# The second of two edge orders is put in place during an edge sum instead of in the sort

### What does this kernel compute?

```python
x = x + L0_gnn(layernorm(x), stack([src, dst]))      # row = src, col = dst
    # twice: agg = segment_sum(x[col], row); deg = max(segment_sum(1, row), 1)
    #        x = silu(layernorm((x + agg / deg) @ W.T + b) * g + beta)
x = x + moe_ffn(layernorm(x))                         # 8 experts, top 2
x = x + L1_gnn(layernorm(x), src, dst, edge_weight)
    # agg = segment_sum(edge_weight * x[src], dst)
    # x = gelu(layernorm(x @ W_self.T + b_self + agg @ W_msg.T + b_msg) * gamma + beta)
x = x + half_ffn(layernorm(x))                        # top half of each block
```

### What was edited?

The sort still finds both orders, but puts only the first in place: one pair of one-hots a batch, with ScalarE doing the scaling by one field, GpSimd none, and four buffers in place of two. The second order's lane, column and record are kept in memory until sum1. There a new helper runs its 112 batches between the turns: VectorE makes column and lane one-hots after given turns, ScalarE scales (14 pieces a batch), TensorE multiplies two or three turns after the column one-hot was made, and ScalarE copies out each group and at the end loads 32 tiles of `xb`, which served as room, back from `h1`. The loops of TensorE and VectorE over the steps of sum1 are unrolled. sum1 no longer has the column of ones; gnn1 uses the degrees of gnn0.

```diff
-            with pool.Fori(0, LAYERS) as i:
-                for h in range(2):
-                    for b in range(BATCHES):
-                        slot, n, at = b % 2, PER * i + BATCHES * h + b, columns_at(i, h, b)
-                        pool.wait_ge(s_col[0], n + 1)
-                        nc.gpsimd.tensor_tensor(scaled(0, slot, 0), col_hot[0][slot], wide(edge_rec[0][:, at], GC),
-                                                ALU.mult).then_inc(s_value, 1)
...
             def whole(i, h):
-                at = bass.ds(2 * GC * i + GC * h, GC)
-                for k, out in enumerate((p.edge_local[:, at], p.rec1[:, :, at])):
-                    act.wait_ge(s_placed[k], 2 + PER * i + BATCHES * (h + 1))
-                    source = group_out[k][h].rearrange("p (f c) -> p f c", f=2) if k else group_out[k][h]
-                    nc.scalar.activation(out, source, ACT.Copy).then_inc(s_whole[k], 1)
+                act.wait_ge(s_placed, SLOTS + PER * i + BATCHES * (h + 1))
+                nc.scalar.activation(p.edge_local[:, bass.ds(2 * GC * i + GC * h, GC)], group_out[h],
+                                     ACT.Copy).then_inc(s_whole, 1)
             def weigh(i, h, b):
-                slot, n = b % 2, PER * i + BATCHES * h + b
-                act.wait_ge(s_col[1], n + 1)
+                slot, n = (BATCHES * h + b) % SLOTS, PER * i + BATCHES * h + b
+                act.wait_ge(s_col, n + 1)
+                act.wait_ge(s_placed, n + 1)
                 for j in range(BATCH):
                     at = bass.ds(2 * GC * i + GC * h + BATCH * b + j, 1)
-                    for f, value in enumerate((edge_rec[1], weight)):
-                        last = nc.scalar.activation(scaled(1, slot, f)[:, j, :], col_hot[1][slot][:, j, :], ACT.Copy,
-                                                    scale=value[:, at])
+                    last = nc.scalar.activation(values[slot][:, j, :], col_hot[slot][:, j, :], ACT.Copy,
+                                                scale=edge_rec[0][:, at])
                 last.then_inc(s_scaled, 1)
...
                     for h in range(2):
-                        for k in range(2):
-                            pe.wait_ge(s_whole[k], 2 * i + h + 1)
+                        pe.wait_ge(s_whole, 2 * i + h + 1)
                         for b in range(BATCHES):
-                            slot, n = b % 2, PER * i + BATCHES * h + b
-                            for k in range(2):
-                                pe.wait_ge(s_lane[k], n + 1)
-                                pe.wait_ge(s_scaled if k else s_value, n + 1)
-                                rhs = values[k][slot].rearrange("p (c m) -> p c m", c=BATCH)
-                                for j in range(BATCH):
-                                    mm = nc.tensor.matmul(group_out[k][h], lane_hot[k][slot][:, j, :], rhs[:, j, :],
-                                                          start=(b == 0 and j == 0),
-                                                          stop=(b == BATCHES - 1 and j == BATCH - 1))
-                                mm.then_inc(s_placed[k], 1)
+                            slot, n = (BATCHES * h + b) % SLOTS, PER * i + BATCHES * h + b
+                            pe.wait_ge(s_lane, n + 1)
+                            pe.wait_ge(s_scaled, n + 1)
+                            for j in range(BATCH):
+                                mm = nc.tensor.matmul(group_out[h], lane_hot[slot][:, j, :], values[slot][:, j, :],
+                                                      start=(b == 0 and j == 0),
+                                                      stop=(b == BATCHES - 1 and j == BATCH - 1))
+                            mm.then_inc(s_placed, 1)
...
+HOSTED = LAYERS * 2 * BATCHES
+HOT_SLOTS = 3
+BEHIND = 2
+def place_turns():
+    col = [m * 23 // 14 for m in range(HOSTED)]
+    lane = [(46 * m + 23) // 28 for m in range(HOSTED)]
+    return col, lane, [max(a, b) + BEHIND for a, b in zip(col, lane)]
+class HostedPlacing:
+    def __init__(self, p, ctx):
+        self.p = p
+        room = p.xb[:].rearrange("p t d -> p (t d)")
+        widths = HOT_SLOTS * [BATCH * P] + 2 * [BATCH * GC] + HOT_SLOTS * [2 * BATCH * GC]
...
+        self.lane, self.col = p.rec1[:, 0, :], p.rec1[:, 1, :]
+        self.fields = [p.edge_weight[:, EC:2 * EC], p.edge_weight[:, 0:EC]]
+    def make_columns(self, dve, m):
+        if m >= 2:
+            dve.wait_ge(self.s_scaled, m - 1)
+        at = self.col[:, BATCH * m:BATCH * (m + 1)].unsqueeze(2).to_broadcast([P, BATCH, GC])
+        numbers = self.p.chunk_no[:, 0:GC].unsqueeze(1).to_broadcast([P, BATCH, GC])
+        self.p.nc.vector.tensor_tensor(self.col_hot[m % 2], numbers, at, ALU.is_equal).then_inc(self.s_col, 1)
+    def make_lanes(self, dve, m):
+        if m >= HOT_SLOTS:
+            dve.wait_ge(self.s_placed, m - HOT_SLOTS + 1)
+        at = self.lane[:, BATCH * m:BATCH * (m + 1)].unsqueeze(2).to_broadcast([P, BATCH, P])
+        numbers = self.p.iota[:].unsqueeze(1).to_broadcast([P, BATCH, P])
+        self.p.nc.vector.tensor_tensor(self.lane_hot[m % HOT_SLOTS], numbers, at, ALU.is_equal).then_inc(self.s_lane, 1)
+    def place(self, pe, m):
+        group, b = divmod(m, BATCHES)
+        if b == 0 and group >= 2:
+            pe.wait_ge(self.s_whole, group - 1)
+        pe.wait_ge(self.s_lane, m + 1)
+        pe.wait_ge(self.s_scaled, m + 1)
+        for j in range(BATCH):
+            mm = self.p.nc.tensor.matmul(self.out[group % 2], self.lane_hot[m % HOT_SLOTS][:, j, :],
+                                         self.values[m % HOT_SLOTS][:, j, :, :].rearrange("p f m -> p (f m)"),
+                                         start=(b == 0 and j == 0), stop=(b == BATCHES - 1 and j == BATCH - 1))
+        mm.then_inc(self.s_placed, 1)
+    def act(self, act, h1):
+        p, nc = self.p, self.p.nc
+        def weigh(m):
+            act.wait_ge(self.s_col, m + 1)
+            if m >= HOT_SLOTS:
+                act.wait_ge(self.s_placed, m - HOT_SLOTS + 1)
+            for j in range(BATCH):
+                for f, field in enumerate(self.fields):
+                    last = nc.scalar.activation(self.values[m % HOT_SLOTS][:, j, f, :], self.col_hot[m % 2][:, j, :], ACT.Copy,
+                                                scale=field[:, BATCH * m + j:BATCH * m + j + 1])
+            last.then_inc(self.s_scaled, 1)
+        def whole(group):
+            act.wait_ge(self.s_placed, BATCHES * (group + 1))
+            nc.scalar.activation(p.rec1[:, :, GC * group:GC * (group + 1)],
+                                 self.out[group % 2].rearrange("p (f c) -> p f c", f=2), ACT.Copy).then_inc(self.s_whole, 1)
+        LATE = 1
+        for m in range(HOSTED):
+            weigh(m)
+            if m >= BATCHES and m % BATCHES == LATE:
+                whole(m // BATCHES - 1)
+        whole(SPLIT - 1)
+        act.wait_ge(self.s_placed, HOSTED)
+        act.dma_start(p.xb[:, 0:self.tiles_used, :], tiles(h1, 0, self.tiles_used)).then_inc(self.s_back, 16)
+        act.wait_ge(self.s_back, 16)
...
+def sum_over_edges(p, source, order, weighted, fresh, own=None, centre=(), hosts=False):
     nc, v = p.nc, p.nc.vector
     with ExitStack() as ctx:
-        cols = D if weighted else D + 1
+        counts_too = fresh and not weighted
+        cols = D + 1 if counts_too else D
...
         def over_steps(eng, step):
-            if own is None:
+            if hosted:
+                for i in range(STEPE):
+                    step(i, None)
+            elif own is None:
...
                 over_steps(act, step)
                 act.wait_ge(s_kept, NT)
+            if hosted:
+                hosted.act(act, source)
...
                     mm.then_inc(s_sum, 1)
+                    if hosted:
+                        for m, turn_of in enumerate(place_turns()[2]):
+                            if turn_of == QUARTERS * i + k:
+                                hosted.place(pe, m)
...
-            with dve.Fori(0, PIECES // PLAN) as g:
+            def step(g):
...
                     build(k % 2, PAIR * PLAN * g + (k + 2) * TURN, turn + 2)
+                    if hosted:
+                        for n, make in enumerate((hosted.make_columns, hosted.make_lanes)):
+                            for m, turn_of in enumerate(place_turns()[n]):
+                                if turn_of == QUARTERS * g + k:
+                                    make(dve, m)
+            if hosted:
+                for g in range(STEPE):
+                    step(g)
+            else:
+                with dve.Fori(0, STEPE) as g:
+                    step(g)
...
-def gnn_dense(p, wk, mean_of_edges, row_bias, gamma, beta, func, residual, copy, left=None, shift=True):
+def gnn_dense(p, wk, mean_of_edges, row_bias, gamma, beta, func, residual, copy, left=None, shift=True, counted=False):
...
-            if mean_of_edges:
+            if counted:
```

(73 more changed lines are left out.)

2 lines of the change are left out of this document (removed).

### What does the profiler show before the change?

How to read it: one execution, slowest core, us unless ns; L and a number is a source line. 1 busy time by engine, 2 the same in 40 slices (tenths; PEclk the granted TensorE clock), 3 DMA queues, 4 the chain that set the end, 5 groups by cost and what they waited for, 6 DMA issues and landing times. The chain is left out here.

```text
span 5750.4 us, 76765 instructions
## 1 busy us (share of the span) xinstructions
PE 4326.2 (75%) x20122; PEld 3542.2 (62%) x20123; DVE 3269.1 (57%) x7392; ACT 1074.1 (19%) x3201; POOL 2832.0 (49%) x2733
## 2 busy tenths in 40 slices
PE   6588888777777777777776099999818888887559
PEld 3388866555555555555665088888606666766447
DVE  8999975555555655555557011111158877877741
ACT  0377750000000400000005022222121000000612
POOL 0144447777776277777750600000165777776121
PEclk8899989999989999999998599999958999999769
DMA  4300013333332233333321221221152333333430
GB/s 164 64 1 1 1 32 97 101 103 101 102 99 81 81 97 101 103 101 102 99 83 39 89 97 64 93 88 60 53 180 81 104 104 104 104 104 97 151 96 17
DMA packets 251973, 494.44 MB, mean 86 GB/s; under 512 B 61558, under 2 KB 145185, under 8 KB 251841
## 3 DMA queue, kind: packets, MB, share of 16 engines
q0 software_dynamic: 125632, 344.11, 20.5%
q1 hardware_dynamic: 125120, 147.87, 7.9%
q10 hardware_dynamic: 1088, 1.05, 0.1%
HBM read 486.30 MB, written 90.68 MB: 100 GB/s over the span
## 5 line engine op out<-in xcount | busy, mean ns | idle before, releaser
L975 PE MATMUL sum_sums<-sum_got,sum_onehot 128*128 x9408 | 2253.8, 395 | 701.2 <-SPq L113 612.8
L975 PEld LDWEIGHTS sum_sums<-sum_got,sum_onehot 128*128 128x128 f32 x9408 | 1796.3, 196 | 1146.4 <-issue 899.4
L909 POOL DMA_INDIRECT sum_got<-xn,edge_row x1568 | 1541.4, 983 | 552.6 <-issue 476.1
L1172 DVE TENSOR_TENSOR acc<-acc,sum_sums 128x257 f32 (+1 forms) x2352 | 992.5, 422 | 1108.2 <-PE sum_sums L975 856.0
L909 POOL DMA_INDIRECT sum_got<-h,edge_row x784 | 788.2, 1005 | 352.1 <-issue 238.5
L1699 POOL DMA_INDIRECT moe_out_c_got<-moe_out,place_i x98 | 95.2, 972 | 880.9 <-PEq L1657 851.4
L254 POOL TENSOR_TENSOR acc<-acc,edge_row 128x686 f32<-128x686 f32 x112 | 230.8, 2061 | 552.3 <-DVE acc L497 552.3
L1134 DVE TENSOR_TENSOR sum_onehot<-iota,edge_local 128x1024 f32<-128x1024 f32 x396 | 482.9, 1220 | 7.3 <-PEq L2343 7.2
L1930 DVE TENSOR_TENSOR moe_f_y<-moe_f_ps_y,moe_b 128x256 f32<-128x256 f32 x112 | 42.2, 419 | 705.5 <-PE moe_f_ps_y L1865 705.5
L1360 ACT ACTIVATE gnn_g_flip<-gnn_g_psflip 128x256 f32<-128x256 f32 x147 | 54.5, 371 | 2055.4 <-PE gnn_g_psflip L1335 2055.1
L1129 DVE TENSOR_SCALAR sum_onehot<-iota,sum_now 128x128 f32<-128x128 f32 x1584 | 424.8, 359 | 7.5
(11 more groups left out here) (482 smaller groups left out, 4332.3 us busy)
## 6 DMA issues: line engine op xcount, KB each, us to landing
xb<-in_L_ffn_W SPq DMA_DIRECT2D x112, 1024.0 KB
sum_got<-xn,edge_row POOLq DMA_INDIRECT x1568
moe_in<-acc SPq DMA_DIRECT2D x28, 512.0 KB, 6.4
moe_f_xin<-moe_in SPq DMA_DIRECT2D x56, 256.0 KB
moe_out<-moe_f_y SPq DMA_DIRECT2D x56, 256.0 KB
xn<-xb SPq DMA_DIRECT2D x14, 896.0 KB, 8.0
sum_got<-h,edge_row POOLq DMA_INDIRECT x784
h<-xb SPq DMA_DIRECT2D x7, 896.0 KB, 4.1
```

What stands on the lines that cost most here:

```text
L909: pool.indirect_dma_start(got[:, c % SU, 0:D], None, source, bass.IndirectOffsetOnAxis(ap=p.edge_row[:, c:c + 1], axis=0)).then_inc(s_got[ ...
L975: mm = nc.tensor.matmul(sums[k % 2][j], onehot[:, ((k % 2) * HALF + j) * PAIR + r, :], pair[:, r, :], start=(r == 0), stop=(r == PAIR - 1))
L1172: v.tensor_tensor(a, a, sums[k % 2][j], ALU.add).then_inc(s_added[j], 1)
```

### How long did it take before?

| | us |
|---|---|
| median of the runs | 5750.05 |
| profiled execution, own time | 5752.18 |
| its span | 5750.4 |
| TensorE busy (share of the span) | 4326.2 (75%) |
| VectorE busy | 3269.1 (57%) |
| GpSimd busy | 2832.0 (49%) |
| ScalarE busy | 1074.1 (19%) |
| all fetches of the sums, GpSimd (sum0 and sum2, then sum1) | 1541.4 and 788.2 |

### What happened to the run time?

Run time went down by 4.1%.

The kernel after takes 5514.02 us (median of four runs, 5513.41 to 5518.80) against 5750.92 us for the kernel before on the same chip: a ratio of 0.9586 (95% interval 0.9571 to 0.9600), 237 us less. 5595 us was forecast, in a range of 5535 to 5655, so the gain was half as large again as forecast. The profiled execution after spans 5517.1 us.

A forecast was written before the change was run, and what follows sets the result against it. The prediction took ScalarE's scalings to bound the sort's placing, and fetches, then TensorE after the change, to bound sum1. 5750 - 235 (sort) + 80 (sum1) = 5595 us, range 5535 to 5655.

The forecast's parts named there:

- the price of ScalarE's scalings: Sort's placing: one scaling costs 0.364 us, so 14 take 5.1 us a batch and 7 take 2.55 us.
- 30 us for handing over and group ends: Sort's placing after: 10 us for handing over, 20 us for eight group ends where ScalarE waits for the last products.
- 315 us for the placing: Sort after the change: 112 batches at 2.55 us, 285 us, plus the 10 and 20 us extras.
- the 235 forecast: Sort: placing only the first order was to save 235 us, from 550 us to 315 us.
- 243 us: Sort before: records are put in place from about 243 to 793 us, a stretch of 550 us.
- ScalarE as the bound: Sort's placing: ScalarE bounds it at 5.1 us a batch before and still sets the pace at 2.55 us after.
- 80 us were forecast: sum1: growth of 80 us, made of 52 us of TensorE excess and 28 us for waits between turns.
- TensorE as the new bound: sum1: 307 us of moved products exceed the 255 us slack; 1040 us of products against 988 us of turns.
- the bound by 52 us: sum1: TensorE's 1040 us of products exceed today's 988 us of turns by 52 us.
- The scalings and the hosted products: sum1: ScalarE's 569 us fit beside the stage; TensorE's moved products, 307 us, were not all to fit the 255 us slack.
- The reload of 32 tiles: Tiles of xb: reloading them, dropping the 257th column and skipping one memset were worth a few us at most.

### Why was the prediction wrong?

The main cause of the measured gain of 237 us (5750.92 to 5514.02 us): with one order in place of two, the sort's placing of 112 batches fell from 557 to 237 us, and the sort by 318.5 us; slower fetches in sum1, which took over the second order, gave 86.6 us back.

- **The step that failed: the price of ScalarE's scalings, 0.364 us each.** The prediction multiplied the length of one scaling by the count, 7 x 0.364 = 2.55 us a batch after the change, and with 30 us for handing over and group ends got 315 us for the placing. Scalings overlap: they are 0.362 us long but begin every 0.268 us, so seven take 1.88 us, and 112 x (2.55 - 1.88) = 75 us. The placing took 237 us. That is 78 of the 83 us that the sort won beyond the 235 forecast, and the time came out 81 us under the forecast. Nearly all of the rest is the start of the placing before, which the prediction read as 243 us; VectorE's first test began at 237.16. The Trainium skill, "ScalarE: Activation LUTs", section "What ACT_TABLE_LOAD costs", says that back-to-back activations overlap by about 93 ns; the trace agrees, 0.362 - 0.268 = 0.094 us.
- **What bounded the sort before was VectorE, held up by GpSimd, and not ScalarE.** The prediction had ScalarE as the bound at 14 x 0.364 = 5.1 us a batch. That is 571 us for 112 batches, more than the 550 us that it read for the whole stretch. The 14 scalings take 3.8 us. VectorE ran its four tests a batch without a gap, one of them 2.00 us long in place of 0.87 because it began during GpSimd's multiplication. With half of ScalarE's scalings left out, the kernel before took only some 18 us less; with GpSimd's multiplication left out, the test fell to 0.87 us and the kernel took 72 us less. With GpSimd's multiplication put back into the kernel after, the test was at 2.00 us again and the time rose by some 84 us. So part of the gain came from a detail of the change that the prediction passed over: the first order's scaling moved from GpSimd to ScalarE. Only after the change does ScalarE set the pace, busy for 144 of 160 us.
- **sum1 grew by 86.6 us where 80 us were forecast, but by luck: the mechanism was another.** The prediction had TensorE as the new bound, 1040 us of products against 988 us of turns. TensorE was busy for 984 of 1117 us and idled 144 us for data; with six of seven hosted products left out the kernel took only 24 us less. The fetches stayed the bound: with the 0.30 us between them they fill the stage, and each took longer to issue, 1.116 us in place of 1.005. A fetch that begins while VectorE compares two inputs from SBUF stands until the comparison ends. The comparison by which each turn of sum1 makes its one-hots was there before the change and held the fetches for 784 x (1.005 - 0.945) = 47 us, as most fetches that began during it began near its end. The hosted work shifted it, and the hold rose to 784 x (1.116 - 0.945) = 134 us: 106 us by the turn's own comparison and 28 us by the hosted ones, whose effect on the fetches the prediction put at nothing. An estimate from the timeline: a held fetch ends 0.82 us behind the comparison, so it loses what is left of the comparison less 0.13 us; a comparison of 1.22 us that falls anywhere in a row of fetches 1.25 us apart then costs 1.09 x 1.09 / (2 x 1.25) = 0.48 us in the mean, 93 us for 196 turns.
- **Shown by the cure.** With one input of all these comparisons held in PSUM, a fetch took 0.945 us in the mean, sum1 shrank from 1113.3 to 979.7 us, and the kernel took 5385.45 us, 0.9356 of the kernel before against 0.9586 for the change as it was. TensorE was then busy for 948 of 984 us, so it would not have been the bound by 52 us either. The Trainium skill, "SBUF — State Buffer", section "Who interferes with whom", says that a VectorE instruction with two SBUF inputs contends with a GpSimd instruction that reads SBUF; both cases here agree, 2.00 us against 0.87 for the test behind the multiplication, and fetches of 1.84 us against 0.95. The same section tells of a probe in which a `tensor_tensor` did not stall DMA, and infers that making descriptors needs only the write interface; for these indirect fetches the measurement says that a comparison of two SBUF inputs does hold them, and it decides.
- **What was right.** The scalings and the hosted products found room beside the turns. The reload of 32 tiles cost nothing at the end: from the last fetch of sum1 to the end it is 2766.5 us with the reload and 2766.3 with nothing hosted. The stage lengths outside the two stages stayed within 3 us.
- **What stays open.** With nothing hosted, sum1 still spanned 1049.8 us and not 1026.7, all of it by fetches held during the turn's own comparison (70 us in place of 47). The unrolled loops or the dropped 257th column move that comparison, and which of them was not tried.

### What carries over to other kernels?

Take the pace of back-to-back instructions from the distance between their starts in a timeline, or from the engine's busy time in a stretch divided by all its instructions there (430 us for 1573, 0.27 us). Neither the mean length of one nor the busy time of one group will do: the group that the prediction read had 81.6 us for 224, 0.364 us each, because every second scaling stood in another group. Then hold the sum against the length of the stretch, and ask of each engine whether it idles before you call it the bound. Where a stage is paced by GpSimd, its indirect fetches included, look at what VectorE runs when a fetch begins: a comparison of two SBUF inputs holds the fetch. Moving a constant operand to PSUM freed it (0.945 us a fetch), and testing against one scalar a partition nearly did (0.959 us in sum0, from 1.006). Work that is hosted beside a bound can cost more through the moments at which it shifts other instructions than through its own time.

### What was not expected of the hardware?

The cost of the turn's comparison in sum1 depended on when it began: 47 us before the change, with most fetches beginning near its end, and 125 us with the hosted products but nearly none of the hosted comparisons, for the same 196 comparisons of 1.22 us. VectorE's additions, of one input from PSUM and one from SBUF, did not hold a fetch: after the change 188 fetches of sum1 began during one, and they took 0.945 us in the mean. Comparisons with one input in PSUM took the same 1.22, 1.08 and 0.86 us as with both in SBUF.
